# Loading the first layer's matrices and mask with 8 KB runs

## The chip, the cores and the metric

The kernel runs on the 8 cores of one Trainium2 chip. Each core computes one of 8 batch items, with its own copy of all weights; the cores exchange nothing. The metric is the device time of the slowest core in microseconds (us). A profile takes one execution apart; its times count from the first instruction of the core that is shown, here the slowest, core 7.

## What is computed

For each batch item x is 128 rows by 512 features, in float32. The reference, cut to what matters:

```python
# x, ctx: (8, 128, 512); one pre-norm decoder layer
attn = einsum('ds,td->st', w1, w2) * sparse_mask       # 512 x 512, all three matrices 512 x 512
x = x + gelu(einsum('bds,st->bdt', layernorm(x), attn) + b2)
h = rmsnorm(layernorm(x)) * ln_weight
q, k, v = h @ w_q.T, ctx @ w_k.T, ctx @ w_v.T           # 32 heads of 128: each w is 4096 x 512
x = x + layernorm(x) + softmax(q k^T + position_bias, masked) v @ w_out.T
x = x + layernorm(x) @ weight.T + bias + lora(layernorm(x))
```

The three lines after the first are the attention's; its four weights are 8 MB each, 32 MB together, and are read once.

## The kernel before

The program is written by hand in five instruction streams: SP (SyncE) issues the large loads, ACT (ScalarE) the small ones and computes, PE (TensorE) multiplies, DVE (VectorE) and POOL (GpSimd) do the rest. Each load increments a semaphore when it has landed, and whoever needs it waits for that semaphore.

SP's order of loads is fixed: the first quarter of the first layer's two matrices (`w12`, 512 KB, both matrices' rows side by side, so that each of 128 partitions gets one run of 4 KB), then x (256 KB), the other three quarters of `w12`, the sparse mask (1 MB, four runs of 2 KB to a partition), the tail of the context (64 KB), the last layer's weight (1 MB), and then the `stream`: 32 chunks of 1 MB of attention weights, each partition's part one run of 8 KB. The chunks go into a ring of 12 places. From the 13th chunk on, SP waits before each load until TensorE has used up the chunk that lay in that place (`chunk_used`). The last two chunks are loaded as four quarters each, 2 KB to a partition. After the first chunk the position bias comes in (512 KB).

TensorE's order is fixed too. It first multiplies the two matrices of the first layer, by quarters `d` of the inner dimension, each after a wait for its own `w12_in[d]`. After the second quarter it forms the flag that chooses the short attention and transposes the normalised x (`turn`, line 574). Then come the last two quarters; DVE multiplies each of the four product blocks by the mask (line 465), and TensorE multiplies x by the masked blocks (line 600). Lora and centring of the last layer's weight follow (lines 606 and 611), then the attention: for every chunk of four heads, keys, scores, softmax, values and output, each kind with its own chunk of the stream (lines 684 and 719 use the chunks), and the last layer.

DVE's order around the change: statistics of x, the flag, then a wait for all the small lora loads of ACT's queue (line 449), the lora mask (up to line 458), and only then the four products with the sparse mask (line 465).

Of the kernel before, what the change touches and what calls it, by code (L numbers as in the profile page):

```python
# [28 lines left out]
P = 128  # L29
# [19 lines left out]
def build(nc, x, keep_mask, w12, sparse_mask, b2, stream, ctx_tail, ctx_all, bias_tail, bias_all, ln_weight,  # L49
          ffn_weight, ffn_bias, lora_a, lora_b, lora_starts, batch_index, out, lora_rank):  # L50
    S, D = x.shape
    DC = D // P
# [12 lines left out]
    with ExitStack() as ctx:  # L65
        def sb(name, shape, dt=F32):
            return ctx.enter_context(nc.sbuf_tensor(name, shape, dt))

        def sem(name):
            return ctx.enter_context(nc.semaphore(name))  # L70
# [4 lines left out]
        w12_sb = sb("w12_sb", [P, DC, 2, D])  # L75
        sp_mask = sb("sp_mask", [P, DC, D])
# [64 lines left out]
        last_vo_ps, x2_ps, f_ps = (vo_ps, g_ps, g_turn_ps, s_ps), (vo_ps, g_ps), (k_ps, v_ps)  # L141


        w12_in = [sem(f"w12_in{c}") for c in range(DC)]
        x_in, sp_in, keep_in, small_in, lora_in = sem("x_in"), sem("sp_in"), sem("keep_in"), sem("small_in"), sem("lora_in")
        ctx_in, bias_in, ffn_w_in = sem("ctx_in"), sem("bias_in"), sem("ffn_w_in")
        full_ctx_in, full_bias_in = sem("full_ctx_in"), sem("full_bias_in")
# [39 lines left out]
        def cols(c):  # L187
            return slice(c * P, (c + 1) * P)

        def half_of(i):  # L190
            return slice(i * (D // 2), (i + 1) * (D // 2))
# [30 lines left out]

        @block.sync
        def _(sp):
            def load_w12(c):
                sp.dma_start(w12_sb[:, c].rearrange("p m t -> p (m t)"), w12[c]).then_inc(w12_in[c], 16)

            load_w12(0)
            sp.dma_start(x_rows[:], x).then_inc(x_in, 16)
            for c in range(1, DC):  # L230
                load_w12(c)
            sp.dma_start(sp_mask[:], sparse_mask.rearrange("(c p) t -> p c t", p=P)).then_inc(sp_in, 16)
            sp.dma_start(ctx_tail_sb[:].rearrange("p c k -> p (c k)"), ctx_tail).then_inc(ctx_in, 16)
            sp.dma_start(ffn_w[:].rearrange("p c t -> p (c t)"), ffn_weight).then_inc(ffn_w_in, 16)
            for n in range(len(ORDER)):
                if n >= RING:

                    sp.wait_ge(chunk_used, n - RING + 1)
                if n < len(ORDER) - 2:
                    sp.dma_start(weights[:, n % RING, :], stream[n]).then_inc(weights_in[n % RING], 16)  # L240
                else:

                    for c in range(DC):
                        quarter = slice(c * D, (c + 1) * D)
                        sp.dma_start(weights[:, n % RING, quarter],
                                     stream[n][:, quarter]).then_inc(last_in[n - len(ORDER)][c], 16)
                if n == 0:
                    sp.dma_start(bias_of[fast], bias_tail).then_inc(bias_in, 16)
            for i in range(2):
                sp.wait_ge(result_done, i + 1)  # L250
                sp.dma_start(out[:, half_of(i)], result[:, half_of(i)]).then_inc(out_stored, 16)
            sp.wait_ge(out_stored, 32)
# [318 lines left out]
        def _(pe):  # L571
            def turn(dst, src, n):
                for c in range(n):
                    t = pe.transpose(dst[:, cols(c)], src[:, cols(c)], ident[:])  # L574
                return t


            for d in range(DC):
                pe.wait_ge(w12_in[d], 16)
                for c in range(DC):  # L580
                    mm = pe.matmul(mix_ps[c][:], w12_sb[:, d, 0, cols(c)], w12_sb[:, d, 1, :], start=d == 0, stop=d == DC - 1)  # L581
                    if d == DC - 1:
                        mm.then_inc(mix_done, 1)
                if d == 1:
                    pe.wait_ge(ones_done, 2)
                    pe.wait_ge(early_done, 1)
                    pe.matmul(spread_ps[:, 0:1], mean_of[:], early_keep, start=True, stop=True).then_inc(flag_summed, 1)
                    pe.wait_ge(ident_done, 1)
                    pe.wait_ge(x_normed, 1)
                    turn(turn_ps, norm_rows, DC).then_inc(x_turn_done, 1)  # L590
# [321 lines left out]
```

## Time and profile before

| | us |
|---|---|
| median of 3 runs | 134.69 (134.35 to 134.87) |
| profiled execution: span of the slowest core, 7 | 133.2 |
| profiled execution: span of the fastest core, 6 | 129.6 |
| TensorE (PE) busy on core 7 | 104.2 (78% of the span) |
| VectorE (DVE), ScalarE (ACT), GpSimd (POOL) busy | 41.9, 27.9, 13.8 |
| moved on core 7 | 39.28 MB, mean 295 GB/s over the span |
| share of the 16 DMA engines taken by SP's queue | 87.7% |

The span is from the first to the last instruction of a core. The profiled execution has no time of its own beside its span; the median of the runs is 1.5 us above it. Busy times say how much work an engine had, not whether it was waited for: engines overlap, and the waits tell which of them ends a stretch.

### The profile page before, as it was taken

Reading aid. Unit: us, or ns where it says so; the run is one execution under the profiler, and the core shown is the slowest. Engines: PE = TensorE matmul, PEld = TensorE weight load, DVE = VectorE, ACT = ScalarE, POOL = GpSimd, SP = SyncE. Lnnn points to the kernel's source line nnn. Section 1 sums busy time; section 2 is a strip of 40 time slices with the busy share of each in tenths; the row PEclk is TensorE's granted clock in tenths of the full one; section 3 lists DMA queues with packets and bytes.
Section 4 is the critical chain, followed back from the end, with each engine's and each line's share of the span. In section 5 each row is a group of like instructions: output and inputs, shape, how many; then the busy total and the mean of one; then the engine's idle time right before and its main releaser. Section 6 shows DMA issues by size and latency. Waiting matters only on the chain.

```text
span 133.2 us, 2347 instructions; the slowest of 8 cores (129.6 to 133.2 us)
## 1 busy us (share of the span) xinstructions
PE 104.2 (78%) x978; PEld 62.4 (47%) x978; DVE 41.9 (31%) x119; ACT 27.9 (21%) x69; POOL 13.8 (10%) x30
## 2 busy tenths in 40 slices
PE   0299999999980278697879899898846736999991
PEld 0134544343330252382727495765523603956690
DVE  0130045302968010225344414252502312040252
ACT  0320100104138000101221313233211220143320
POOL 3030000000575900000000000000000000000050
PEclk9999988859999555558999999999999998699998
DMA  2989999999999999999999999999999999993002
GB/s 74 252 254 261 324 368 325 327 352 340 337 330 354 332 345 347 352 332 340 322 345 327 332 325 349 354 325 337 345 349 335 327 354 325 257 316 143 6 0 79
DMA packets 8162, 39.28 MB, mean 295 GB/s; under 512 B 1394, under 2 KB 1778, under 8 KB 4180
## 3 DMA queue, kind: packets, MB, share of 16 engines
q1 hardware_dynamic: 7440, 38.87, 87.7%
q10 hardware_dynamic: 708, 0.22, 0.8%
q8 instruction: 9, 0.15, 0.4%
q14 instruction: 5, 0.04, 0.1%
HBM read 38.82 MB, written 0.26 MB: 294 GB/s over the span
## 4 chain that ended last, share of the span: by engine, by line
PE 60%; DMA 24%; issue 6%; DVE 6%; ACT 2%; DVEq 0%
DMA weights<-stream 20%; PE bank L581 13%; PE bank L684 10%; PE bank L719 9%; PE bank L735 5%; PE bank L574 5%; PE bank L780 5%; PE bank L600 4%; DMA w_sb<-w 4%; PE bank L611 3%; PE bank L606 3%; DVE g_rows L512 3%; ACT g_turned L383 1%; PE bank L595 1%; PE bank L596 1%
## 5 line engine op out<-in xcount | busy, mean ns | idle before, releaser
L684 PE MATMUL bank<-weights,ctx_tail_sb 128*32 128x128 f32 x512 | 20.2, 302 | 8.7 <-issue 6.9
L581 PE MATMUL bank<-w_sb 128*128 128x512 f32 x32 | 17.5, 710 | 6.0 <-DMA w_sb<-w 6.0
L684 PEld LDWEIGHTS bank<-weights,ctx_tail_sb 128*32 128x32 f32 x512 | 15.4, 120 | 13.8 <-issue 11.9
L581 PEld LDWEIGHTS bank<-w_sb 128*128 128x128 f32 x32 | 7.1, 229 | 14.7 <-issue 8.7
L719 PE MATMUL bank<-weights,k_turned 128*32 128x512 f32 x64 | 10.0, 681 | 3.5 <-DMA weights<-stream 3.5
L780 PE MATMUL bank<-g_turned,q_turned 128*128 128x128 f32 x64 | 10.0, 306 | 2.1 <-ACT g_turned L383 2.1
L735 PE MATMUL bank<-prob_turned,vo_rows 128*128 128x128 f32 x64 | 11.1, 306 | 0.0
L719 PE MATMUL bank<-weights,v_turned 128*32 128x128 f32 (+1 forms) x112 | 9.4, 415 | 1.4 <-DMA weights<-stream 1.4
L780 PEld LDWEIGHTS bank<-g_turned,q_turned 128*128 128x128 f32 x64 | 8.9, 215 | 3.0 <-ACT g_turned L383 1.8
L324 POOL TENSOR_TENSOR x_lo<-x_turned,x_hi 128x256 fp32r<-128x256 f32 x2 | 1.5, 734 | 80.9 <-ACT x_hi L416 80.9
L735 PEld LDWEIGHTS bank<-prob_turned,vo_rows 128*128 128x128 f32 x64 | 9.1, 208 | 1.5 <-issue 1.2
L512 DVE COPY g_rows<-bank 128x512 f32<-128x512 f32 x8 | 5.5, 692 | 13.0 <-PE bank L719 13.0
L529 DVE TENSOR_TENSOR score<-bank,bias_tail_sb 128x128 f32<-128x128 f32 x8 | 2.3, 292 | 23.0 <-PE bank L780 23.0
L574 PE MATMUL bank<-ident,g_rows 128*128 128x128 f32 x32 | 6.2, 323 | 3.7 <-DVE g_rows L512 3.7
L383 ACT COPY g_turned<-bank 128x512 f32<-128x512 f32 x8 | 4.7, 586 | 18.8 <-PE bank L574 18.8
L385 ACT ACTIVATE score<-score 128x128 f32<-128x128 f32 x8 | 2.5, 310 | 20.6 <-DVE score L533 20.6
L574 PEld LDWEIGHTS bank<-ident,g_rows 128*128 128x128 f32 x32 | 3.9, 159 | 5.7 <-DVE g_rows L512 5.7
L496 DVE COPY k_rows<-bank 128x128 f32<-128x128 f32 x8 | 2.3, 290 | 12.1 <-PE bank L684 12.1
L600 PE MATMUL bank<-sp_mask,x_turned 128*128 128x512 f32 x8 | 5.5, 856 | 0.0
L266 POOL TENSOR_TENSOR numbers<-numbers 128x1 f32<-128x1 f32 x4 | 2.2, 555 | 31.6 <-DVE numbers L431 31.1
L317 POOL TENSOR_TENSOR ffn_w_lo<-ffn_w,ffn_w_hi 128x512 fp32r<-128x512 f32 x4 | 4.9, 1269 | 1.6 <-ACT ffn_w_hi L363 1.6
L574 PEld LDWEIGHTS bank<-ident,k_rows 128*128 128x128 f32 x8 | 1.2, 150 | 7.8 <-DVE k_rows L496 5.3
(103 smaller groups left out, 105.7 us busy)
## 6 DMA issues: line engine op xcount, KB each, us to landing
weights<-stream SPq DMA_DIRECT2D x30, 1024.0 KB, 23.2
w_sb<-w SPq DMA_DIRECT2D x4, 512.0 KB, 9.2
weights<-stream SPq DMA_DIRECT2D x8, 256.0 KB, 21.6
sp_mask<-sparse_mask SPq DMA_DIRECT2D x1, 1024.0 KB, 15.4
ffn_w<-ffn_weight SPq DMA_DIRECT2D x1, 1024.0 KB, 17.4
bias_tail_sb<-bias_tail SPq DMA_DIRECT2D x1, 512.0 KB, 20.4
x_rows<-x SPq DMA_DIRECT2D x1, 256.0 KB, 5.7
out<-gelu_rows SPq DMA_DIRECT2D x2, 128.0 KB, 1.8
```

Of the source, the lines that this page charges most:

```text
L317: pool.tensor_tensor(ffn_w_lo[:, c, :], ffn_w[:, c, :], f32(ffn_w_hi[:, c, :]), ALU.subtract).then_inc(ffn_w_lo_done, 1)
L383: act.copy(g_turned[:], g_turn_ps[:]).then_inc(g_turn_copied, 1)
L512: dve.tensor_copy(g_rows[:], g_ps[:]).then_inc(g_copied, 1)
L574: t = pe.transpose(dst[:, cols(c)], src[:, cols(c)], ident[:])
L581: mm = pe.matmul(mix_ps[c][:], w12_sb[:, d, 0, cols(c)], w12_sb[:, d, 1, :], start=d == 0, stop=d == DC - 1)
L600: mm = pe.matmul(y_ps[:], x_turned[:, c, :], mix[:, c, :], start=False, stop=c == DC - 1)
L606: pe.matmul(lora_ps[c][:], lora_a_sb[0:RANKS, cols(c)], lora_b_sb[0:RANKS, :], start=True, stop=True).then_inc(lora_done, 1)
L611: mm = pe.matmul(center_ps[:], mean_of[:], ffn_w[:, c, :], start=c == 0, stop=c == DC - 1)
L684: mm = pe.matmul(dst[group_rows(j), 0:P], ctx_of[:, c, :], w[:, c, j, :], start=c == 0, stop=c == DC - 1)
L719: mm = pe.matmul(dst[group_rows(j), at], rows[:, group_rows(j)], w[:, j, of_axis, :], start=True, stop=True)
L735: return pe.matmul(x2_turn_ps[c // 2][:, cols(c % 2)], vo_rows[:, cols(c)], prob_turned[:, v % plan.prob_slots, :], start=False, stop=v == ...
L780: mm = pe.matmul(s_ps[:, 0:P], q_turned[:, c, :], g_turned[:, cols(c)], start=c == 0, stop=c == DC - 1)
```

## The change

The host lays the two matrices of the first layer out as two halves instead of four quarters, so that a load of one half (1 MB) gives each partition one run of 8 KB. The mask is laid out by partitions, so that its one load gives each partition one run of 8 KB in place of four runs of 2 KB. SP issues two loads of `w12` in place of four, the first ahead of x and the second behind it. TensorE waits for a half before its first and its third quarter. What lies in the core's memory afterwards is the same.

```diff
-        w12_in = [sem(f"w12_in{c}") for c in range(DC)]
+        w12_in = [sem(f"w12_in{h}") for h in range(2)]
...
-            def load_w12(c):
-                sp.dma_start(w12_sb[:, c].rearrange("p m t -> p (m t)"), w12[c]).then_inc(w12_in[c], 16)
+            def load_w12(h):
+                sp.dma_start(w12_sb[:, 2 * h:2 * h + 2].rearrange("p c m t -> p (c m t)"), w12[h]).then_inc(w12_in[h], 16)
 
             load_w12(0)
             sp.dma_start(x_rows[:], x).then_inc(x_in, 16)
-            for c in range(1, DC):
-                load_w12(c)
-            sp.dma_start(sp_mask[:], sparse_mask.rearrange("(c p) t -> p c t", p=P)).then_inc(sp_in, 16)
+            load_w12(1)
+            sp.dma_start(sp_mask[:].rearrange("p c t -> p (c t)"), sparse_mask).then_inc(sp_in, 16)
...
             for d in range(DC):
-                pe.wait_ge(w12_in[d], 16)
+                if d % 2 == 0:
+                    pe.wait_ge(w12_in[d // 2], 16)
...
-        "w12": np.stack([a(L0_attn_w1).reshape(DC, P, D), a(L0_attn_w2).T.reshape(DC, P, D)], axis=2).reshape(DC, P, 2 * D),
-        "sparse_mask": a(L0_attn_sparse_mask), "b2": a(L0_attn_b2),
+        "w12": np.stack([a(L0_attn_w1).reshape(2, 2, P, D), a(L0_attn_w2).T.reshape(2, 2, P, D)],
+                        axis=3).transpose(0, 2, 1, 3, 4).reshape(2, P, 4 * D),
+        "sparse_mask": chunked(a(L0_attn_sparse_mask)), "b2": a(L0_attn_b2),
```

## Rows read from the trace of the kernel before

**Rows 1.** The cores' spans: time from first to last instruction, mean granted clock.

```profile
core 6: 129.6 us, clock 0.887
core 7: 133.2 us, clock 0.891
```

**Rows 2.** The page's 40 slices of core 7: DMA busy in tenths, and packets.

```profile
DMA  2989999999999999999999999999999999993002
...
DMA packets 8162, 39.28 MB, mean 295 GB/s; under 512 B 1394, under 2 KB 1778, under 8 KB 4180
```

**Rows 3.** The chain that ended last, core 7: start, length, what.

```profile
0.72 5.19 DMA w_sb<-w
...
45.74 1.97 PE bank L684 x32
...
83.47 26.80 DMA weights<-stream
```

**Rows 4.** The weights' users on core 7, then core 6: idle until landed, times.

```profile
  DMA weights<-stream: 6.4, 4
...
  DMA weights<-stream: 3.0, 4
```

**Rows 5.** Issues in order of time, core 7: start, length, engine, line, load, count.

```profile
1.63 1.66 SPq L226 DMA_DIRECT2D w_sb<-w  x3
...
4.61 0.52 ACTq L340 DMA_DIRECT2D lora_b_sb<-lora_b  x1
...
7.10 23.54 SPq L240 DMA_DIRECT2D weights<-stream  x11
...
57.20 4.63 SPq L240 DMA_DIRECT2D weights<-stream  x2
```

**Rows 6.** Time to landing, core 7: chunk 14; second matrix quarter; all quarters; mask; lora_b.

```profile
weights<-stream SPq DMA_DIRECT2D x1, 1024.0 KB, 14.6
...
w_sb<-w SPq DMA_DIRECT2D x1, 512.0 KB, 7.9
...
DMA to landing us min/median/max: 5.2/9.2/11.5
...
sp_mask<-sparse_mask SPq DMA_DIRECT2D x1, 1024.0 KB, 15.4
...
lora_b_sb<-lora_b ACTq DMA_DIRECT2D x1, 96.0 KB, 12.9
```

**Rows 7.** Stretches of core 7: busy by engine, then granted clock, DMA share, GB/s.

```profile
2.00:14.00 12.00, 8.04 (x15) 3.58 (x16) 1.63 (x6) 2.10 (x2) 1.05 (x3) 1.00 0.90 249
14.00:19.00 5.00, 5.00 (x16) 2.44 (x15) 1.44 (x11) 0.59 (x1) 0.00 (x0) 0.86 1.03 353
...
44.00:104.00 60.00, 48.53 (x642) 32.40 (x643) 18.79 (x59) 12.00 (x33) 2.65 (x3) 0.86 1.00 339
115.00:120.00 5.00, 4.83 (x63) 3.40 (x66) 1.69 (x6) 1.43 (x5) 0.00 (x0) 0.96 0.97 314
```

**Rows 8.** The same view, two late stretches of core 0.

```profile
115.00:120.00 5.00, 3.34 (x54) 2.17 (x50) 0.00 (x0) 1.20 (x5) 0.00 (x0) 1.00 0.93 256
119.00:122.00 3.00, 2.32 (x37) 1.32 (x37) 0.29 (x1) 0.80 (x3) 0.00 (x0) 1.00 0.94 358
```

**Rows 9.** Core 7's start in order of time; in brackets idle time and releaser.

```profile
9.01 0.81 ACT L344 ACTIVATE norm_rows<-x_rows,numbers 128x512 f32<-128x512 f32 x1 [2.58 <-POOL numbers L279]
...
15.36 8.58 PE L581 MATMUL bank<-w_sb 128*128 128x512 f32 x16
...
17.58 0.17 DVE L449 CAST numbers<-ints 128x4 f32<-128x4 int32 x1 [2.38 <-DMA lora_b_sb<-lora_b]
...
18.73 0.48 DVE L458 TENSOR_SCALAR lora_a_sb<-lora_a_sb,numbers 48x512 f32<-48x512 f32 x1
...
20.90 0.69 DVE L465 TENSOR_TENSOR sp_mask<-bank,sp_mask 128x512 f32<-128x512 f32 x1 [1.69 <-PE bank L581]
...
26.18 5.52 PE L600 MATMUL bank<-sp_mask,x_turned 128*128 128x512 f32 x8
```

## The prediction

> **What bounds the kernel now.** I read the cores' spans first. Core 7 ends last, at 133.2 us, and core 6 first, at 129.6 [rows 1]; the sums below are made for core 7 and then held against core 6. Next the slices: from the second slice until the stream is through, the DMA engines are at "9" in nearly every one [rows 2]. That says that the transfers never run dry, not yet that they set the end. Three more views say that.
>
> The chain of waits shows one step of 26.80 us, a weight chunk that SP issues at 83.47 and that lands at 110.27; TensorE goes on only then [rows 3]. From there to the end the chain is the attention's own serial work. TensorE idles for weights 6.4 us in all on core 7 and 3.0 us on core 6 [rows 4]: late in the run it has caught up with the transfers. And the ring still holds work when a slot comes free: chunk 14 is issued at 57.20 and lands 14.6 us later, at 71.8, and chunk 15 has been issued by 57.20 + 4.63 = 61.83, 10.0 us before that [rows 5, 6]; I read the early issues for this, where TensorE frees slots latest. I take it from these two cores that all 8 are bound by the sum of their transfers: a microsecond saved anywhere in the queue moves every later landing, and with it the end, as long as TensorE's cover of 3.0 to 6.4 us lasts.
>
> Last, the rate by stretch on core 7. From 2 to 14 us it is 249 GB/s with the engines 0.90 busy; from 14 to 19 us, when the mask is among what arrives, 353; from 44 to 104, chunks in 8 KB runs alone, 339 [rows 7]. The first stretch is where the matrices with 4 KB runs arrive, so a shortage is there to be had. The question is whether the run length makes it.
>
> **The change part by part.** *Bytes and packets.* The matrices are 4 x 512 KB = 2.10 MB and become 2 x 1 MB; the mask stays one load of 1.05 MB. Packets fall from 512 + 512 to 256 + 128, one for each partition and run, so 640 of 8162 go, and of the 4180 under 8 KB all 1024 [rows 2]. No byte goes.
>
> *Price of run length.* The trace holds no load of these matrices in 8 KB runs, so I bound it. Below: zero. The stretch from 14 to 19 us carries 2 KB runs of the mask at 353 GB/s, above the 339 of pure 8 KB runs [rows 7], and on core 0 the last stretch, 2 KB quarters alone, still makes 358 [rows 8]. Above: the whole shortage of the first stretch, 12 us x (1 - 249/339) = 3.2 us [rows 7]. Between: for the matrices I divide out the idle share, 249/0.90 = 277 GB/s, so 2.10 MB take 7.58 us instead of 6.19 at 339, 1.4 us less. That stretch also holds the small loads of ACT's queue and the start of everything, which 8 KB runs do not cure, so I take half, 0.7 us. For the mask the stretch from 115 to 120 us, mostly 2 KB quarters, made 314 GB/s at 0.97 busy on core 7 and 256 at 0.93 on core 0 [rows 7, 8], that is 324 and 275; at their middle, 299, the 1.05 MB take 3.5 us instead of 3.1, 0.4 us less. Sum: 1.1 us, between 0 and 3.2. I lean to the lower half because two of three rows with 2 KB runs show no loss.
>
> Here the Trainium skill speaks against the change: "DMA: Bandwidth & Descriptors", section "Why small descriptors are slow (HBM only)", puts the loss down to some 3 cycles per packet beside one cycle per 32 bytes. By that rule, as an estimate, 2 KB runs lose 4.5%, 4 KB 2.3% and 8 KB 1.2%, which would make the whole gain about 0.2 us (3.3% of 3.1 us and 1.1% of 6.2 us) instead of 1.1. The 324 and 275 GB/s against 339 would be losses of 4% and 19%, so the trace bears it out in one row and not in the other.
>
> *SP issues.* Two of four issues go (three take 1.66 us, so 0.6 us each), and the mask's pattern gets simpler. SP is ahead of its transfers: the 11 chunk loads from 7.10 us on take it 23.54 us because it is held back [rows 5]. Worth nothing; were SP late, 1.1 us.
>
> *The start of TensorE.* The first product now waits for 1 MB instead of 512 KB. Today the first load lands at 0.72 + 5.19 = 5.9 us [rows 3], and the second, behind the 256 KB of x, at 1.63 + 7.9 = 9.5 [rows 5, 6]. That is 768 KB in 3.6 us, so 512 KB cost 2.4 us. Bounds: 1.5 us (0.52 MB at 339 GB/s) and 3.6 us (the second load's whole time). I take 2.4: the products start near 8.4 instead of 5.96. x lands up to as much later, so its normalised rows, started at 9.01 today, come near 11.4 + 0.8; TensorE asks for them just ahead of 15.36 + 2.4 [rows 9]. The second half, due by 14.8 us even at today's pace (issued by 1.63 + 1.66, landed in at most 11.5 [rows 5, 6]), is asked for at 15.36 + 2.4. So nothing adds to the 2.4 us, and the whole head slides: attention from 45.74 to about 48.1 [rows 3]. What hides this is the ring (10.0 us of backlog at chunk 15) and TensorE's later waits: of core 7's 6.4 us, 2.4 + 1.1 are used, and 2.9 stay. Core 6 has 3.0 us and uses 3.5, but it ends 3.6 us ahead of core 7, so it doesn't become the last. If the cover were gone, the 2.4 us would be paid in full.
>
> *DVE.* The first mask product, at 20.90, waits for TensorE, not for the mask [rows 9]: an earlier mask is worth nothing there, and the product slides to 23.3. ACT's small loads are treated under rival 2.
>
> *Sum.* 133.2 - 1.1 = 132.1 us for the span. The median of the runs, 134.69, lies 1.5 us above the profiled span; with the same 1.5 us I forecast **133.6 us**.
>
> **The rivals.** *1. The runs don't matter.* The rate of the first stretch is that of a start, with small loads between the big ones and engines that stand idle. For it: the rows at 353 and 358 GB/s with 2 KB runs [rows 7, 8], and the idle share of 0.10, which no packet length explains. Against it: the 115 to 120 us rows. Gain 0 to 0.67 us: 134.0 to 134.7, no measurable change. (0.5%, 0.67 us, is about what a measurement of this kernel can tell from no change.) The rule on packet cycles above ends here too.
>
> *2. ACT's queue falls behind (slower).* lora_b, 96 KB, takes 12.9 us to land [rows 6]: small loads move only between the big packets. If each small packet waits for one big one, packets that are 2 to 4 times longer stretch these flights. lora_b is issued at 4.6 [rows 5] and DVE waits for it today until 17.58; behind that wait stand 1.6 us of DVE work and then the four mask products (the first from 20.90, 0.69 us), and behind the first of those TensorE's product with x at 26.18 [rows 9]. Core 7's cover is 6.4 us, so the run is slower by over 0.7 us once that product starts after 26.2 + 7.1 = 33.3, that is, with lora_b later than 33.3 - 0.7 - 1.6 = 31.0: a flight of 26.4 us, 2.05 times today's. At 2.3 times it lands at 34.3, the product starts 10.4 us late, and the run takes 134.7 + 10.4 - 6.4 = 138.7 us. Against it: the bytes do not grow; x, matrices and mask are 3.4 MB, and from 2 to 31 us even 249 GB/s bring 7.2 MB. The Trainium skill's "DMA: Bandwidth & Descriptors", section "Queues, rings and completion order", states that an engine goes round its queues packet by packet; lora_b's flight agrees with that.
>
> *3. Run length is all of it.* The first stretch runs at 339 GB/s: 3.2 us, 131.5 us. TensorE's limit on core 7, 133.2 + 2.4 - 6.4 = 129.2 of span, wouldn't stop it. Against it: the same rows as for rival 1, and the idle share.
>
> **How the numbers follow.** Forecast, gain 0.67 to 2 us (132.7 to 134.0): 0.48. Rival 3 and what lies beyond 2 us: 0.08. Rival 1, with small losses up to 0.5%: 0.33. Rival 2, and a head that slides further than its cover: 0.11. So faster 0.56, same 0.33, slower 0.11. The range leaves out rival 2, the far half of rival 3 and the upper edge of rival 1: 132.2 to 134.9 us. The likeliest case alone has 132.7 to 134.0.
>
> **What the changed profile would show.** Right: 7522 packets, 3156 of them under 8 KB; a rate above 249 GB/s from 2 to 14 us; the mask's flight a microsecond or so below 15.4 [rows 6]; first product near 8.4, attention near 48; waits for weights shorter than 6.4 us on the slowest core; the chunk of 110.27 landing about 1.1 us earlier and the end with it. Rival 1: the same rate and landings, only the head later. Rival 2: DVE's wait for lora_b far beyond 17.58, mask products after it, fewer waits for weights. Wrong in any case if the first matrix landed so late that TensorE, not the stream, set the end: then waits for weights would be gone and the ring's issues would follow TensorE throughout.

## The result, and the profile after

The changed kernel took 138.35 us in the median (137.14 to 139.21, 4 runs) and the kernel before, run beside it, 134.78. The ratio of the compared runs is 1.023, interval 1.015 to 1.031: slower, where 133.6 us was forecast. Compared ratios leave out executions in which one die was disturbed or which took over 1.5% more than the fastest of the same kernel, so a ratio and the two medians beside it need not agree, and a fall of the clock like those below often lies in what is left out. On a second chip the same kernel gave 1.008 [1.002, 1.014], on a third 1.011 [0.997, 1.024]. On two of three chips the interval lies above 1: a loss, of a size between 1 and 3 us that these runs don't fix. Over all executions whose core spans are on record, the median core span is 131.7 us for the kernel before (96 executions) and 132.3 for the changed one (24), and some core ended after 134 us in 41 of the 96 and in 21 of the 24.

The profiled execution first, its cores' spans and mean granted clocks. They answer [rows 1].

```profile
core 0: 136.0 us, clock 0.870
core 1: 133.0 us, clock 0.893
core 2: 132.9 us, clock 0.909
core 3: 134.3 us, clock 0.873
core 4: 134.5 us, clock 0.879
core 5: 130.5 us, clock 0.930
core 6: 132.3 us, clock 0.893
core 7: 134.6 us, clock 0.891
```

The median core went from 131.3 to 133.7 us, and the slowest is now core 0, which before took 132.1. The four slowest cores (0, 7, 4, 3) are also the four with the lowest clock. The page's slices of core 0, against [rows 2]:

```profile
PEclk9999988866999855556999999999999999985569
DMA  4999999999999999999999999999999999970002
...
DMA packets 7490, 39.28 MB, mean 289 GB/s; under 512 B 1362, under 2 KB 1746, under 8 KB 3124
```

The change did what it says: 672 packets fewer in all, 1056 fewer under 8 KB (the forecast had 640 and 1024; the other 32 are among those under 512 B). The experiments below show where the 32 belong: the mask alone takes away its 384 and no more, the halves 288 where 256 were forecast, with two loads fewer, so 16 small packets go with each load. The new thing on this core is at the end of the clock's row: "5569", half clock from the fourth last slice on, where no transfer is left to hide it.

**Where the end lies.** In the chain of waits, SP's last awaited chunk and what follows it, core 0 before (start, length, what):

```profile
89.62 30.44 DMA weights<-stream
...
123.34 0.36 PE bank L719 x8
123.70 0.42 PE bank L735 x2
```

The same of core 0 after; the chunk answers that of [rows 3]:

```profile
0.72 6.86 DMA w_sb<-w
...
48.30 1.97 PE bank L684 x32
...
93.94 25.78 DMA weights<-stream
...
124.06 0.59 PE bank L719 x8
124.65 0.73 PE bank L735 x2
```

Before, the chunk lands at 120.06 and the core ends 12.0 us later. After, it lands at 119.72, 0.3 us earlier, and the core ends 16.3 us later: the same eight products take 0.59 us for 0.36, the same two 0.73 for 0.42. Stretches of core 0 after, cut where the clock changes (columns: stretch, length, TensorE busy and instructions, granted clock, DMA share, GB/s):

```profile
114.00:121.40 7.40, 5.49 (x83) 1.00 0.91 263
121.40:131.60 10.20, 10.20 (x69) 0.50 0.06 24
131.60:133.00 1.40, 1.40 (x14) 0.98 0.00 0
```

And of core 0 before:

```profile
114.00:121.40 7.40, 5.32 (x78) 1.00 0.97 287
121.40:129.00 7.60, 7.60 (x82) 1.00 0.13 49
```

For 10.2 us TensorE is at 0.50, the 1.2 GHz level, behind the last awaited weights: a late fall, as it is called below. Ahead of that it had idled 3.0 us for weights between 112 and 124 us, 2.1 us on core 0 before. The distance from that landing to the end is a clean measure. On the seven cores before whose chain ends on such a landing (117.5 to 120.1 us) it is 12.0 to 12.1 us, all alike. After, cores 1, 2, 5 and 6, with no late fall, have 12.0; cores 3 and 7, at 0.50 for 6.8 us, have 14.9; core 0, for 10.2 us, 16.3. (Core 4's fall comes earlier, at 115.2, and its chain hangs on another chunk.) A late fall costs 2.9 to 4.3 us, and the metric takes the slowest of eight cores. In all the profiles of this case, those of the experiments below among them, every core whose chain ends on this same load fits: 70 cores without a late fall end 12.0 to 12.2 us after it, eight with a fall of 6.8 us 14.9, nine with one of 10.2 us 16.3 to 16.4, one with 13.7 us 17.4.

Two things that core 0 doesn't show belong here. First, landings moved too. Cores 1 and 2, without a late fall, end 2.2 and 2.7 us later than before because that load lands 2.2 and 2.8 us later. Over the eight cores the last load of the stream lands at 123.8 us in the mean, before at 123.1; in two later profiles of the changed kernel it is 123.6 and 123.3, and 123.2 and 123.5 in two of a kernel with the old runs (the late head below). So whether the change delays the last landing by some tenths is open; it didn't bring it 1.1 us forward. Second, the kernel before had such a fall on its slowest core. Core 7's chain hangs on the landing at 110.28, and behind it, with no later wait for weights, its clock reads:

```profile
112.00:115.40 3.40, 3.11 (x15) 0.50 0.87 248
```

**Where the rate went.** Core 2 before, head of the run (columns as above):

```profile
0.00:20.00 20.00, 13.48 (x31) 0.98 0.89 281
2.00:14.00 12.00, 7.48 (x13) 1.00 0.97 275
14.00:19.00 5.00, 5.00 (x17) 0.94 1.04 392
```

Core 2 after:

```profile
0.00:20.00 20.00, 11.76 (x24) 0.98 0.83 257
2.00:14.00 12.00, 5.76 (x7) 1.00 0.94 283
14.00:19.00 5.00, 5.00 (x17) 0.98 0.88 278
```

Over the eight cores the stretch from 2 to 14 us went from 246 GB/s (206 to 275) to 274 (257 to 299). That is the forecast's gain: 28 GB/s for 12 us, 0.34 MB, 1.0 us. The next stretch, 14 to 19 us, went from 376 (338 to 406) to 308 (253 to 347): 68 GB/s for 5 us, 0.34 MB, all of it given back. To 20 us the means are 261.4 and 260.4 GB/s. The queues show what moved. Core 2 before, from 2 to 14 us (SP's queue is q1, ACT's q10; packets, MB, share of 16 engines):

```profile
q1 hardware_dynamic: 1073, 3.07, 87.2%
q10 hardware_dynamic: 706, 0.22, 9.3%
```

Core 2 after, the same stretch, then 14 to 19 us:

```profile
q1 hardware_dynamic: 597, 3.38, 91.4%
q10 hardware_dynamic: 459, 0.02, 2.5%
...
q1 hardware_dynamic: 268, 1.21, 72.6%
q10 hardware_dynamic: 233, 0.18, 15.3%
```

ACT's queue has some 708 packets, 0.22 MB. Before, 659 of them (mean over the cores) are through by 14 us; after, 434, and 255 follow from 14 to 19 us, where 49 did. Their price has not changed: on core 2 before 9.3% of 12 us on 16 engines, 17.9 us of engine time; after 4.8 + 12.2 = 17.0. SP's packets became fewer and longer, so fewer small ones went by between them, and the small ones were paid for later. lora_b shows it; core 2 before, then after (KB, us to landing), as the last of [rows 6]:

```profile
lora_b_sb<-lora_b ACTq DMA_DIRECT2D x1, 96.0 KB, 10.1
```

```profile
lora_b_sb<-lora_b ACTq DMA_DIRECT2D x1, 96.0 KB, 16.4
```

The Trainium skill, "DMA: Bandwidth & Descriptors", section "Queues, rings and completion order", states that each DMA engine goes round the queues it has work for, a packet at a time. These rows agree with it.

The experiments below line up by it, too. Of the 708 packets, through by 14 us in the mean over the cores: 659 before, 667 and 685 with the old runs and a late head; 597 with the mask alone in 8 KB runs, 613 and 590 with the matrices alone, 489 and 474 with all but the first half; 434, 413 and 433 in three profiles of the changed kernel.

Behind lora_b stands DVE's work of [rows 9]. Core 7 after:

```profile
21.20 0.17 DVE L448 CAST numbers<-ints 128x4 f32<-128x4 int32 x1 [3.67 <-DMA lora_b_sb<-lora_b]
...
22.76 1.27 DVE L464 TENSOR_TENSOR sp_mask<-bank,sp_mask 128x512 f32<-128x512 f32 x2
```

Before, the first mask product waited for TensorE on all eight cores; after, on five of them, core 7 among these, it follows the lora work without a gap, so there lora_b sets its start.

### The profile page after: what moved, and what is told of

Read it like the earlier page. It is cut to its first block, busy times and chain, and to the rows that moved or that the text cites. A ratio compares the mean times of both kernels' runs of the same rounds, so it can differ in the third digit from the quotient of the medians.

```text
span 136.0 us, 2345 instructions; the slowest of 8 cores (130.5 to 136.0 us)
## 1 busy us (share of the span) xinstructions
PE 107.4 (79%) x978; PEld 64.2 (47%) x978; DVE 41.8 (31%) x119; ACT 27.8 (20%) x69; POOL 13.8 (10%) x30
## 4 chain that ended last, share of the span: by engine, by line
PE 62%; DMA 24%; issue 6%; DVE 3%; ACT 1%; DVEq 0%; SPq 0%
DMA weights<-stream 19%; PE bank L581 13%; PE bank L684 10%; PE bank L719 10%; DMA w_sb<-w 5%; PE bank L573 5%; PE bank L735 5%; PE bank L780 5%; PE bank L600 4%; PE bank L611 3%; PE bank L606 3%; DVE g_rows L511 3%; PE bank L656 3%; ACT g_turned L382 1%; PE bank L595 1%
## 5 line engine op out<-in xcount | busy, mean ns | idle before, releaser
L581 PE MATMUL bank<-w_sb 128*128 128x512 f32 x32 | 18.0, 727 | 7.6 <-DMA w_sb<-w 7.6
L719 PE MATMUL bank<-weights,v_turned 128*32 128x128 f32 (+1 forms) x112 | 10.8, 466 | 3.0 <-DMA weights<-stream 3.0
L735 PE MATMUL bank<-prob_turned,vo_rows 128*128 128x128 f32 x64 | 11.9, 318 | 0.3 <-ACT vo_rows L391 0.3
L573 PE MATMUL bank<-ident,g_rows 128*128 128x128 f32 x32 | 5.7, 305 | 3.8 <-DVE g_rows L511 3.8
L719 PEld LDWEIGHTS bank<-weights,v_turned 128*32 128x32 f32 x112 | 2.9, 120 | 4.9 <-issue 2.8
L520 DVE COPY vo_rows<-bank 128x128 f32<-128x128 f32 x4 | 1.2, 292 | 12.9 <-PE bank L719 12.9
## 6 DMA issues: line engine op xcount, KB each, us to landing
ffn_w<-ffn_weight SPq DMA_DIRECT2D x1, 1024.0 KB, 17.4
```

The lines of the kernel that those rows point to most:

```text
L719: mm = pe.matmul(dst[group_rows(j), at], rows[:, group_rows(j)], w[:, j, of_axis, :], start=True, stop=True)
L735: return pe.matmul(x2_turn_ps[c // 2][:, cols(c % 2)], vo_rows[:, cols(c)], prob_turned[:, v % plan.prob_slots, :], start=False, stop=v == ...
```

## The experiments

Each ratio is against the kernel before on the same chip. Repeats stand together.

**Each part alone.** The mask in 8 KB runs, matrices as before:

```diff
-            sp.dma_start(sp_mask[:], sparse_mask.rearrange("(c p) t -> p c t", p=P)).then_inc(sp_in, 16)
+            sp.dma_start(sp_mask[:].rearrange("p c t -> p (c t)"), sparse_mask).then_inc(sp_in, 16)
...
```

> The kernel before with the mask alone in 8 KB runs; the matrices stay in quarters. Late-head theory (the first product starts later, the whole of TensorE's order slides, slots come free later and the last waits for weights fall into the end, where the granted clock drops to 0.5): the first product stays near 6 us, so 0.995 to 1.002 of the time before (134.0 to 135.0 us). Long-run theory (packets of 8 KB among the small loads make the transfers uneven and the last engine's landings later): about a third of the loss, 1.005 to 1.01.

Measured: 1.002 [0.996, 1.008]. No loss is shown for the mask alone, but the ratio compares 3 of its 11 executions. The median of all 11 is 137.41 us, beside 134.71, and 8 of them have a core over 134 us; so has the profiled one, where core 4 is at 0.50 from 119.9 us for 10.2 us and ends 16.3 us after its load.

The matrices in halves, mask as before (the other lines of the change without that one), twice:

> The kernel before with the matrices in two halves of 8 KB runs; the mask stays in 2 KB runs. Late-head theory: all of the loss, 1.015 to 1.03 (136.7 to 138.8 us), first product at 7 to 8.3 us and attention 2 to 3 us later than before. Long-run theory: two thirds of the loss, 1.012 to 1.02.

> The matrices in two halves of 8 KB runs, the mask as in the kernel before; the same kernel as the earlier one, whose runs gave no ratio. Theory (the later start of TensorE, which the halves bring, moves its waits into the serial end): most of the loss is here, ratio 1.006 to 1.02, first product at 7 to 8.4 us, mean of the waits for weights after 112 us above 2 us a core. Rival (only halves and mask together lose, the mask by taking the place of the context's load): ratio 0.998 to 1.004, waits after 112 us near the 1.0 us of the kernel before.

Measured: no ratio the first time (median 135.91, too few runs to compare); 1.005 [0.998, 1.011] the second, from 5 of 12 executions (the median of all 12 is 137.09, beside 135.40). Neither expectation is settled by that. First product at 6.8 to 9.2 us, no late fall in either profile, and the rate as in the changed kernel but weaker: 260 and 256 GB/s from 2 to 14 us, 348 and 352 from 14 to 19, 263.6 and 263.0 to 20 us.

**The head.** Old runs, but two quarters ahead of x and TensorE waiting for two at a time:

```diff
             load_w12(0)
+            load_w12(1)
             sp.dma_start(x_rows[:], x).then_inc(x_in, 16)
-            for c in range(1, DC):
+            for c in range(2, DC):
...
-                pe.wait_ge(w12_in[d], 16)
+                if d % 2 == 0:
+                    pe.wait_ge(w12_in[d], 16)
+                    pe.wait_ge(w12_in[d + 1], 16)
```

> The kernel before, all loads in their old runs of 4 KB and 2 KB; the second quarter of the matrices goes ahead of x, and TensorE waits for two quarters before its first product and for the other two before its third. Only the head is late, no packet is longer. Late-head theory: 1.015 to 1.03 (136.7 to 138.8 us) with 8162 packets, the clock at 0.5 for some us after 112 us on the slowest cores. Long-run theory: 0.998 to 1.005.

> The kernel before with its old runs of 4 and 2 KB, but two quarters of the matrices ahead of x and TensorE waiting for two at a time. By the theory the head alone brings the loss: first product at 7 to 8.4 us, waits for weights after 112 us near 2 us a core, ratio 1.005 to 1.015 (the first such run gave 1.001 and spoke against it). By the rival the ratio is 0.997 to 1.004 once more, and the later head is free, as the prediction had it.

Measured: 1.001 [0.995, 1.006] and 1.003 [0.998, 1.007]. In the compared executions TensorE's later start by itself is free within 0.9 us. My theory after the first runs had been that it moves the waits, and with them the fall of the clock, into the serial end. Twice no loss: that theory fell as an account of the loss. But both profiles have the late fall with every run of the old length: core 2 of the first (14.9 us from landing to end), cores 3 and 7 of the second (16.3 and 14.9). Core 3:

```profile
119.40:129.60 10.20, 10.20 (x68) 0.50 0.13 48
```

So a late fall needs no long run.

The reverse, long runs with the old start (first half in two quarters of 4 KB, second half and mask in 8 KB):

```diff
             load_w12(0)
             sp.dma_start(x_rows[:], x).then_inc(x_in, 16)
...
+            load_w12(1)
+            sp.dma_start(w12_sb[:, 2:4].rearrange("p c m t -> p (c m t)"), w12_rest).then_inc(w12_in[2], 16)
...
```

> The mask and the second half of the matrices in 8 KB runs, the first half in two quarters of 4 KB with TensorE waiting for each as before: 2.1 of the 3.1 MB have long runs, and the head is early. Late-head theory: 0.993 to 1.002 (133.8 to 135.0 us), first product at 4.4 to 6.5 us. Long-run theory: 1.012 to 1.02.

> The changed kernel, but its first half of the matrices in two quarters of 4 KB runs, so that TensorE starts on the first quarter as in the kernel before; second half and mask in 8 KB runs. Theory (the later start moves TensorE's waits to where they lower the clock of the serial end): first product at 4.4 to 6.5 us, waits for weights after 112 us near 1.1 us a core, no clock of 0.5 after 114 us, ratio 0.996 to 1.003. Rival (the long runs delay what comes behind them, head or no head): the late waits of the changed kernel, near 2 us a core, and a ratio of 1.005 or more.

Measured: no ratio the first time (median 136.88); 1.021 [1.011, 1.032] the second. First product 4.6 to 6.5 us, as meant. That sides with the rival: the long runs lose, the head does not. But the ratio compares 2 of six executions, which spread from 134.33 to 138.72 us, and the profile, which is the fastest of them, has no late fall; the first profile has one, on core 3 (0.50 for 10.2 us, 16.4 us from landing to end). It speaks for the long runs and doesn't prove them. Its head shows the giving back again: 268 GB/s from 2 to 14 us, 309 from 14 to 19, 259.1 to 20 us.

**The changed kernel again**, on two more chips:

> The changed kernel once more, on another chip and over more rounds. Clock theory (on some core the granted clock falls to 0.5 at about 120 us, after the last waits for weights, and the serial end then takes 3 to 4 us more; the change makes this frequent): a core that ends over 134 us in most runs, 1.01 to 1.03. Chance theory (one core in eight may be hit with either kernel, and the four runs were unlucky): 0.995 to 1.005, hit as often as the kernel before.

> The changed kernel as it is, as the control for the next runs on the same chip. Theory (late falls of the granted clock carry the loss beyond some tenths): ratio 1.008 to 1.023 as twice before, median of the core spans about 132.3 us, and in the profile at least one core with a clock of 0.5 in its last 15 us. Rival (the earlier ratios were those chips' own): ratio below 1.005.

Measured: 1.008 [1.002, 1.014] and 1.011 [0.997, 1.024]. In the first one's profile cores 0 and 5 have the late fall. Core 0 of it:

```profile
114.00:121.20 7.20, 4.64 (x74) 1.00 0.87 255
121.20:128.00 6.80, 6.80 (x53) 0.50 0.06 22
128.00:131.00 3.00, 3.00 (x28) 0.99 0.00 0
```

It ends 14.9 us after its last awaited chunk landed, and core 5 too, as cores 3 and 7 above; cores 2, 6 and 7, without a fall, 12.0 (the chains of the other three hang on other chunks). Same price for the same length, in another execution on another chip. In the second one's profile core 1 has it (6.8 us, 14.9).

**Keeping TensorE busy.** Six products that nobody reads, ahead of the last five waits for weights, 512 columns wide, in the changed kernel and in the one before:

```diff
+                def hold(n):
+                    if plan is fast:
+                        for _ in range(n):
+                            pe.matmul(k_ps[:], ident[:], x_rows[:], start=True, stop=True)
...
+                hold(2)
                 last_by_weights(0, 0)
```

> The changed kernel with six products of 128x512 whose result nobody reads, placed before TensorE's last five waits for weights (one, one, one, one, two), to fill these waits with work. Nothing else changes. Clock theory: no core's clock falls after 112 us, so no core ends over 134 us, and the time is that of the kernel before within 0.5%, or up to 1% below it. If the stream alone set the loss: no better than the changed kernel, and up to 2 us slower for the added products.

> The kernel before with the same six products. Clock theory: 0.99 to 1.003, with fewer of the long runs that the kernel before has too. If the products only cost: 1.005 to 1.02.

Measured: 1.025 [1.021, 1.030] and 1.019 [1.013, 1.024]. No core's clock falls in the serial end, in either; but the products took 6.2 us of TensorE on core 0, and the median core went to 134.6 and 133.5 us (132.5 in the changed kernel's profile on the same chip, 131.3 in that of the kernel before). With no late fall in the profiles, this loss goes to the products themselves. Shorter ones (128 columns, 2.4 us in all):

```diff
-                            pe.matmul(k_ps[:], ident[:], x_rows[:], start=True, stop=True)
+                            pe.matmul(k_ps[:, 0:P], ident[:], x_rows[:, 0:P], start=True, stop=True)
```

> The changed kernel with short products of 128x128 that nobody reads, at six places ahead of the last five waits for weights (one each, two ahead of the last). Theory (the loss is the granted clock falling to 0.5 in the serial end, after a wait for weights): a product of 128 columns costs about a quarter of the 0.86 us of the earlier, long ones, and stands in a wait, so the median of the core spans stays within 0.6 us of the changed kernel's 132.3; no core has a clock of 0.5 after 112 us; the slowest core falls to 133 to 134 us and the ratio to 1.000 to 1.006. Rival (the loss lies in later landings, the clock only goes with it): the falls go, the slowest core stays at 134 us or more, the ratio at 1.008 or more. If the dose is too small, falls to 0.5 are still seen after 112 us, and nothing is settled.

> The kernel before with the same six short products. It gives the price of the products alone: by either theory 0 to 1.2 us on the median core (131.6 us without them), ratio 1.000 to 1.008, and no clock of 0.5 after 112 us. The difference to the changed kernel with the same products is then the change without late falls: 0 to 0.4 us by the theory, 0.6 us and more by the rival.

> The changed kernel with the six short products once more, on the chip of the control. Theory: ratio 1.000 to 1.007, at least 0.005 below the control's, no clock of 0.5 between 114 us and the last 3 us on any core. Rival: the ratio of the control within its interval, whatever the clock does.

Measured: changed 1.004 [0.997, 1.010], before 1.003 [0.999, 1.008], no late fall in either profile: the theory's numbers, though 8 of the 12 executions of the changed one still had a core over 134 us. Then the repeat of the changed one: 1.016 [1.007, 1.025], and core 2 of its profile reads

```profile
114.00:119.80 5.80, 3.70 (x63) 1.00 0.93 244
119.80:130.00 10.20, 10.20 (x78) 0.50 0.20 73
130.00:133.00 3.00, 3.00 (x25) 1.00 0.00 0
```

and ends at 135.9 us, 16.3 after its chunk's landing at 119.58. So six short products don't keep the clock up reliably, and the expectation of this run failed. What stands is the link itself: where the fall comes, the tail is 16.3 us again.

**The small loads.** Four small loads of ACT's queue packed into one, in both kernels:

```diff
-            act.dma_start(keep_u8[:], keep_mask).then_inc(keep_in, 16)
+            act.dma_start(small[:], small_in_rows).then_inc(keep_in, 16)
...
-            act.dma_start(ln_cols[:], ln_weight).then_inc(small_in, 16)
-            act.dma_start(starts_i, lora_starts.partition_broadcast(P)).then_inc(lora_in, 16)
-            act.dma_start(batch_i, batch_index.partition_broadcast(P)).then_inc(lora_in, 16)
```

> The kernel before, run lengths of matrices and mask untouched; four of ACT's small loads (mask row, norm weights, lora starts, batch index: 128 small packets each) become one load of 128 packets. Small-load theory (between 2 and 20 us the small packets, not the run length, hold the rate down): the mean over cores of the bytes landed by 20 us rises by 0.2 to 0.5 MB from 5.1, the stream ends 0.6 to 1.5 us earlier, 0.988 to 0.997. If the start alone, or the bytes' own rate, holds it down: 5.1 MB by 20 us and 0.998 to 1.003.

> The changed kernel, with four small loads of ACT's queue (the mask of the valid positions, the layer norm's weights, the start indices, the batch index) packed into one. Theory (the small loads, not the run length, hold the early rate down): as in the kernel before, the bytes landed by 20 us rise from 5.1 to about 5.3 MB on the mean core, every late landing comes 0.3 to 0.6 us earlier than in the changed kernel, and the ratio to the kernel before falls from 1.008 to 1.023 to between 0.998 and 1.010. Rival (the long runs set the early rate and the small loads only use gaps): bytes by 20 us stay at 5.1 MB and the ratio stays at 1.008 or more.

Measured: 0.993 [0.987, 0.999] in the kernel before, 1.018 [1.009, 1.028] in the changed one. ACT's queue from 2 to 14 us in the changed kernel, core 2:

```profile
q10 hardware_dynamic: 276, 0.22, 8.2%
```

276 packets for 708, all through by 14 us, and to 20 us the mean core moves at 273 GB/s for 260: 13 GB/s for 20 us, 0.25 MB, 0.7 us at 339 GB/s. A part of what the change aimed at lay here: from 2 to 14 us packing takes the kernel before from 246 to 262 GB/s, 16 of the 93 that it is short of 339. What holds down the rest is not shown. In the compared executions the kernel before got 0.7%, 0.9 us. But these are 4 of 11; the median of all 11 is 137.19 us, beside 135.02, and its profile has a core at 0.50 from 119.4 us for 13.7 us, which ends at 137.5, 17.4 us after its load. The changed kernel got the bytes but not the time: core 5 of its profile is at 0.50 from 121.6 us for 6.8 us and ends last, at 134.4, 14.9 us after its chunk; the other seven end at 129.9 to 131.7. Part of the expectation held (the bytes), part failed (the ratio).

Both edits together, packed and with the short products:

> The changed kernel with both: the four small loads packed into one and the six short products. Theory: the packing alone gave the median core 0.6 us back (131.7) and kept the falls (ratio 1.018); the products alone took the falls away (1.004). Together 0.994 to 1.002, no late fall. Rival: no better than the products alone.

> The kernel before with both. Packing alone gave 0.993, the products alone 1.003. Theory: both are small and add, 0.992 to 0.999, which would beat both kernels; the difference to the changed kernel with both is the change by itself with the clock held up, 0 to 0.4 us. Rival (the change loses time in the transfers): that difference is 0.7 us or more.

Measured: 1.007 [0.997, 1.017] changed, 0.995 [0.984, 1.005] before. The intervals are too wide to add to the above. The kernel before with packed loads alone is the one version whose compared ratio lies below 1; that it is faster over all its executions is not shown.

## Why the prediction was wrong, by its own steps

**What bounds the kernel: right in the main.** On seven cores before, the end is the landing of a late load and 12.0 us. On core 7, for which the sum was made, it is the landing at 110.28 and 22.9 us, a fall of the clock among them.

**Price of run length: wrong, the first failed step.** The term was 1.1 us; measured to 20 us it is nothing (261.4 and 260.4 GB/s), and in the mean over the cores the last landing came no earlier. The stretch from 2 to 14 us did gain what the term said, 1.0 us, but I priced that stretch alone and did not ask what else in the queues would then come later. The gain was made by putting off the small packets of the other queue, most of which were paid for in the next 5 us. I had named them ("small loads of ACT's queue") and then given half the shortage to the runs. Rival 1 comes nearest for the transfers, though it expected the rate of the first stretch to stay. The Trainium skill, "DMA: Bandwidth & Descriptors", section "Why small descriptors are slow (HBM only)", has 3 cycles lost per packet, from which the estimate was some 0.2 us. The totals to 20 us agree with it better than with my 1.1.

**SP's issues: not tested by themselves.** They were put at nothing, and the totals leave no room for a gain from them.

**TensorE's start: right in substance.** The first product moved from 5.4 to 7.7 us in the mean over the cores (4.4 to 6.5, then 6.9 to 8.3), 2.3 where 2.4 was said. The attention slid by 1.8 us in the mean, from 44.03 to 48.30 on core 0 and not at all on core 7, for which 48.1 was forecast. The two ratios of the late head by itself show it hidden in the compared executions.

**DVE: right in size, not in the cause. Rival 2: rightly not decisive.** The first mask product slid from 20.90 to 22.76 us on core 7, where 23.3 was said, but there it was lora_b and no longer TensorE that set it. lora_b's flight grew as rival 2 said, on core 7 from 12.9 to 16.2 us, 1.26 times, and by up to 1.66 times on the others. That stays below the 2.05 times from which it would decide on core 7.

**The sum: wrong by what it left out, the second failed step.** It carried the serial work behind the landing over unchanged. On some cores it is now 14.9 to 16.3 us instead of 12.0, at half clock, and this is what made 136.0 us of core 0 out of 132.1: landing 0.3 us earlier, tail 4.3 us longer. The rows had the fall in them: core 7's clock was 0.86 from 44 to 104 us and 0.96 from 115 to 120 [rows 7]. Where a load behind it is still awaited, such a fall costs the end nothing: cores 1 and 4 before were at 0.50 for 3.4 us from 108.4 and 107.6 us on and end 12.0 us after their load like the others. The forecast has no term for it: it didn't ask what a fall costs behind the last awaited transfer. None of the three rivals is what happened, and the 0.11 given to "slower" stood on rival 2 and on a head without cover, neither of which these rows show as the cause.

**What stays open** is why late falls come more often. The profiles alone don't say that they do: 12 cores with a late fall, among those whose chain ends on the load named above, stand in 13 profiles with long runs, 6 in 7 with old ones. The count over all executions with recorded spans does. A core span over 134 us, a sign of a late fall and no proof of one, was found in 52 of 768 core spans of the kernel before and in 8 of 176 with the late head (7% and 5%, old runs); in 12 of 88 with the mask alone, 16 of 128 with the halves and 13 of 80 with long runs and the old start (14, 13 and 16%); and in 48 of 192 of the changed kernel (25%). With the short products it is 5 of 96 before and 22 of 144 changed (5% and 15%). So in these counts the falls go with the long runs. They go with something else too: 12 of 88 with old runs and packed loads (14%).

One more row leans the same way. From 104 to 120 us the five profiles with old runs and unpacked loads move 308 to 311 GB/s, the eleven with long runs and unpacked loads 298 to 304: 7 GB/s for 16 us, 0.3 us at 339 GB/s. With packed loads it is 302 and 307 for old runs, 300 and 305 for long ones. Why transfers at 110 us should feel how the ones at 10 us were cut, no run here says. TensorE's waits for weights from 112 to 124 us don't part the kernels: 0.95 us before, 2.24, 1.74 and 1.21 in the changed kernel, but 1.63 and 1.39 with the late head and old runs, and 1.69 and 1.15 with halves alone, without a fall in either profile.

That a late fall lengthens a core's end by 2.9 us and more is shown, core by core. That the long runs make falls more frequent is counted and not explained. How much of the 0.6 us by which the median core ends later comes from falls and how much from landings is not parted either.

## What to carry to other kernels

A stretch that runs below the rate of another one may owe part of it to the small packets of a second queue; then longer runs only move the bill, so count bytes to a common later time, not the rate of the stretch that improved. Before pricing a change by its transfers, look at the clock's row: a fall that transfers hide is free, and the same fall behind the last awaited landing cost 2.9 to 5.4 us here. When the slowest of eight cores is the metric, an event that strikes one core in eight is the whole result, and one profile says little of how often it strikes: count the spans of all executions.

## What was not expected of the hardware

At half clock the serial end stretched by 2.9 us for 6.8 us of it, by 4.3 us for 10.2 and by 5.4 us for 13.7, the same within 0.1 us on 18 cores and on five chips: less than half the time at 0.50, though TensorE was busy nearly throughout. Four loads of the kernel before carry almost no bytes, and packing them into one, 432 packets fewer of 708, moved more by 20 us (270 for 261 GB/s) than all of the change to 3.1 MB of matrices and mask (260).
